# Raw features as keys and values in a five-layer graph kernel, with the projections moved to the queries and to the results

### Which function is being tuned?

```python
# layer 1 (called "first" or "_1" in the kernel)
type_sum = adj @ x
h = x @ W_sa
s_left, s_right = h @ a_sa[0, :Hd], h @ a_sa[0, Hd:]
e = where(adj != 0, exp(-leaky_relu(s_left[:, None] + s_right[None, :], 0.01)), 0)
attn = e / (e.sum(1) + 1e-5)
x_a = attn @ h                                  # h is the projected x
x_b = adj @ (x @ W_gcnb) + b_gcnb
out = sigmoid(attn_a * x_a + attn_b * x_b)      # attn_a, attn_b: two gates per node

# layer 2
q, k, v = x @ Wq.T + bq, x @ Wk.T + bk, x @ Wv.T + bv
out = softmax(q @ k.T * scale + adj + adj) @ v

# layers 3 and 4, one W (256 x 512) each
Wh, Ws = split(x @ W, 2)
out = leaky_relu((softmax(Wh @ Ws.T) * adj) @ Wh + x, 0.01)
```

### What does the change do?

- Layers 3 and 4: `(x Wh)(x Ws)^T` is computed as `(x M) x^T` with `M = Wh Ws^T`, which TensorE makes once in layer 0 (`both_weights`). Keys are the raw transposed features, loaded from DRAM; ScalarE copies out the high part and GpSimd subtracts for the low part. `prep` is gone from these layers, and the last group of the layer before ends inside the first score pairs.
- Layers 2, 3 and 4: values are the raw features, loaded from DRAM in three chunks (groups 0-1, 2-4, 5-8) and split by ScalarE and GpSimd; the weighed sum is projected by `w_v` or `Wh` where it was transposed. In layers 3 and 4 the first two chunks are issued from ScalarE's DMA queue, the third from SyncE's. In layer 2 `prep` makes keys only.
- Layer 1: both products use the raw features, and the weighed sum is projected by `W_sa`. The right terms of groups 4 to 8 and the left terms of groups 2 to 8 are made during the pairs. The normalised features are stored to DRAM as well (`h_one`).

The diff, cut to its core:

```diff
+            def load_key(n, g):
+                for i in range(DC):
+                    sp.dma_start(split(keys_of(g, 1)[:, i].bitcast(F32), g), several(ht_mid[n - 1], g)[:, :, i])\
+                      .then_inc(layers[n]["key_in"][g], 16)
...
+        def load_values(engine, n, c):
+            source = {2: h_one, 3: h_mid[1], 4: h_mid[2]}[n]
+            g0, g1 = VALUE_CHUNKS[c]
+            of_c = slice(blocks_to(g0), min(blocks_to(g1), NB))
+            engine.dma_start(values[:, of_c, 1, :].bitcast(F32), source[of_c].rearrange("b p d -> p b d"))\
+              .then_inc(layers[n]["value_in"][c], 16)
...
@@ SyncE, attend
+                    if n == 2 and p + LEAD in (1, 3, 5):
+                        load_values(sp, 2, (p + LEAD) // 2)
...
-                    if n < 4 and p == PAIRS - 8:
-                        ...
-                        for staging in range(GROUPS - 2):
-                            stage_ht(n + 1, staging)
+                    if n < 4 and 0 <= p - (PAIRS - LEAD + 4) < GROUPS - 2:
+                        key_group = p - (PAIRS - LEAD + 4)
+                        sp.wait_ge(*s.at("stored", 16 * STORES[n] * (key_group + 1)))
+                        load_key(n + 1, key_group)
                 if n < 4:
                     sp.wait_ge(*s.at("stored", 16 * STORES[n] * (GROUPS - 1)))
-                    stage_ht(n + 1, GROUPS - 2)
+                    load_key(n + 1, GROUPS - 2)
                 store_group(n, GROUPS - 1)
                 sp.wait_ge(*s.at("stored", 16 * STORES[n] * GROUPS))
                 if n < 4:
-                    stage_ht(n + 1, GROUPS - 1)
+                    load_key(n + 1, GROUPS - 1)
+                    load_values(sp, n + 1, 2)
...
@@ TensorE, layer 1
-            for g in range(GROUPS):
-                prep_1(g)
-                if g == 0:
-                    turn_h(phases[0], *end)
-            pe.wait_ge(first["prep_lo"], NB)
+            for g in range(4):
+                right(g)
+                if g < 2:
+                    left(g)
+            pe.wait_ge(first["right_out"], 4)
+            turn_h(phases[0], *end)
+            pe.wait_ge(first["left_out"], 2)
...
-                multiply_1(att_ps, values2, att_hi, att_lo, p, first["att_mm"])
+                multiply_1(att_ps, att_hi, att_lo, p, first["att_mm"])
+                if g == 0 and 1 <= step < GROUPS - 4 + 1:
+                    right(step + 3)
+                if step == 8 and g + 2 < GROUPS:
+                    left(g + 2)
...
@@ TensorE, turn_att (turn_out in the same way, with weights[:, o, MIX_AT[n]:MIX_AT[n] + D])
-                    mm = pe.transpose(bank[:, o * P:(o + 1) * P], att_t[:, o, k * P:(k + 1) * P], ident[:])
+                    mm = pe.matmul(bank[:, 0:D], att_t[:, o, k * P:(k + 1) * P], weights[:, o, 0:D], start=(o == 0),
+                                   stop=(o == DC - 1))
...
@@ TensorE, scores and multiply of layers 2 to 4
+                if n > 2 and g == 0:
+                    pe.wait_ge(*s.at("key_lo", group_of(2 * step + 1) + 1))
...
+                if g == 0:
+                    pe.wait_ge(*s.at("value_lo", group_of(2 * step + 1) + 1))
                 pe.wait_ge(*s.at("lo_done", p + 1))
...
@@ TensorE, attend and the layers
                 query(n, 0)
+                if n > 2:
+                    for k in range(GB[last]):
+                        turn_out(n - 1, last, k)
...
+                    if n > 2 and q == 3:
+                        for k in range(GB[last]):
+                            turn_new_h(n - 1, last, k)
...
-                for g in range(GROUPS):
-                    prep(n, g)
-                    ...
                 if n == 2:
+                    for g in range(GROUPS):
+                        prep(n, g)
+                        ...
+                    pe.wait_ge(*s.at("prep_lo", UNITS))
...
@@ ScalarE
+            KEYS_AT = {0: 5, 1: 6, 3: 7, 9: 8}
+            VALUES_AT = {4: 0, 5: 1, 6: 2, 10: 3, 11: 4, 12: 5, 13: 6, 14: 7, 15: 8}
...
+                    if n > 2 and q in KEYS_AT:
+                        key_hi_part(n, KEYS_AT[q])
...
+                    if q in VALUES_AT:
+                        value_hi_part(n, VALUES_AT[q])
+                    if n < 4 and 0 <= p - (PAIRS - 6) < 5:
+                        key_hi_part(n + 1, p - (PAIRS - 6))
...
                 out_copy(n, GROUPS - 1)
+                if n < 4:
+                    load_values(act, n + 1, 0)
+                    load_values(act, n + 1, 1)
...
@@ GpSimd, attend
-                for p in range(-LEAD, PAIRS):
+                if n > 2:
+                    key_lo_part(n, 0)
+                    key_lo_part(n, 1)
+                    if n == 3:
+                        for k in range(GB[-1]):
+                            rstd_of(GROUPS - 1, k)
+                    for g in range(2, 8):
+                        key_lo_part(n, g)
+                for g in range(3):
+                    value_lo_part(n, g)
+                if n > 2:
+                    key_lo_part(n, 8)
+                value_lo_part(n, 3)
+                value_lo_part(n, 4)
+                for p in range(-4, PAIRS):
                     g, step = divmod(p, STEPS)
+                    if p < 0:
+                        value_lo_part(n, p + 9)
                     if 0 <= p + 1 < PAIRS:
                         lo_part(n, p + 1)
```

More of the change, by code:

```diff
@@ L92, in done_blocks @@
     return 3 * g + k + 1
-UNITS = sum(DC + -(-nb // 2) for nb in GB)
+UNITS = DC * GROUPS
 STORES = {2: 3, 3: 2, 4: 1}
+STORES_1 = 3
 def each(value):
@@ L153, in turn_order @@
                 order.append(("h", g - 1, step - H_STEP[n]))
-    order += [("out", GROUPS - 1, k) for k in range(GB[-1])]
-    if n < 4:
-        order += [("h", GROUPS - 1, k) for k in range(GB[-1])]
+    if n == 4:
+        order += [("out", GROUPS - 1, k) for k in range(GB[-1])]
     return order
@@ L162, with chunk_of, group_of @@
 TURN_OF = {n: {use: t for t, use in enumerate(TURN_ORDER[n])} for n in (2, 3, 4)}
+VALUE_CHUNKS = [(0, 2), (2, 5), (5, GROUPS)]
+def chunk_of(g):
+    return next(c for c, (_, end) in enumerate(VALUE_CHUNKS) if g < end)
+def group_of(block):
+    return block // 3
 def wait_past(engine, semaphore, value):
@@ L418, in graph_layers, with left_bank, right_bank @@
         sum_1_ps = ps[:, 6, 0:MAXW]
-        left_ps = ps[:, 7, 0:MAXW]
+        m_ps = ps[:, 0:2, :]
+        def left_bank(g):
+            return ps[:, g if g < 2 else 7, 0:GW[g]]
+        def right_bank(g):
+            return ps[:, (2, 3, 7, 6)[g] if g < 4 else 7, 0:4 * GB[g]].rearrange("p (b c) -> p b c", c=4)
         def misc_bank(g, k):
@@ L429, in cols_of, with staged, out_bank, h_bank @@
             return slice(blocks_to(g) * P, blocks_to(g) * P + GW[g])
-        def staged(n, g):
-            if n == 2 and g < GROUPS - 2:
+        def staged(g):
+            if g < GROUPS - 2:
                 return stage_2[:, g]
[L435 to L439, removed]
+            part = left_row[:, (g - GROUPS + 2) * 2 * MAXW:(g - GROUPS + 3) * 2 * MAXW]
+            return part.rearrange("p (b c n) -> p b c n", c=DC, n=P)
         def split(row, g):
             return row.rearrange("p (b n) -> p b n", n=P)
[L445 to L452, removed]
-        def prep_units(g):
-            return [("key", 0), ("key", 1)] + [("value", k) for k in range(0, GB[g], 2)]
-        UNIT0 = [4 * g for g in range(GROUPS)]
+        def out_bank(n, g, k):
+            return ps[:, 5 + k, :] if n < 4 and g == GROUPS - 1 else turn_bank(n, ("out", g, k))
+        def h_bank(n, g, k):
+            return ps[:, 5 + k, :] if g == GROUPS - 1 else turn_bank(n, ("h", g, k))
+        def keys_of(g, part):
+            return keys[:, :, part, blocks_to(g) * P:blocks_to(g) * P + GW[g]]
+        KEY_AT, QUERY_AT = D, 2 * D
+        MIX_AT = {2: 0, 3: D, 4: 0}
+        def prep_units(g):
+            return [("key", 0), ("key", 1)]
+        def load_values(engine, n, c):
[4 more added lines that the diff above has]
+              .then_inc(layers[n]["value_in"][c], 16)
+        UNIT0 = [DC * g for g in range(GROUPS)]
         block = ctx.enter_context(nc.Block())
@@ L586, in _ @@
                 sp.dma_start(tile, array).then_inc(first["wts_in"], 16)
+            for i in range(2):
+                sp.dma_start(m_in[:, i], w_stack_t[i].rearrange(rows_of, p=P)).then_inc(first["m_in"], 16)
             by_chunk = (ADJ_FIRST, NCH)
@@ L688, in load_base_1 @@
             def load_base_1(g):
-                wait_past(sp, first["stored"], 32 * g)
+                wait_past(sp, first["stored"], 16 * STORES_1 * g)
                 sp.dma_start(x_1[:, 0:GB[g]], several(x_mid[0], g)).then_inc(first["base_in"], 16)
@@ L694, in store_1 @@
                 sp.dma_start(several(ht_mid[1], g), hto_1[:, 0:GB[g]]).then_inc(first["stored"], 16)
+                sp.dma_start(several(h_one, g), h_1[:, 0:GB[g]]).then_inc(first["stored"], 16)
```

(115 more changed lines are left out.)

300 lines of the change are left out of this document (155 added, 145 removed).

### What does the profiler show before the change?

How to read it: one execution, slowest core, us unless ns; L and a number is a source line. 1 busy time by engine, 2 the same in 40 slices (tenths; PEclk the granted TensorE clock), 3 DMA queues, 4 the chain that set the end, 5 groups by cost and what they waited for, 6 DMA issues and landing times. The chain is left out here.

```text
span 2806.5 us, 43574 instructions
## 1 busy us (share of the span) xinstructions
PE 2646.0 (94%) x15160; PEld 2491.0 (89%) x15160; DVE 2033.5 (72%) x3868; ACT 1552.9 (55%) x2827; POOL 1917.4 (68%) x1270
## 2 busy tenths in 40 slices
PE   3999988999999999999999899999999899999997
PEld 3777777999999978999999789999999689999996
DVE  7888885787777858777777647666677456766676
ACT  4777755566666642444444545656666345556564
POOL 4555533888788823878888707777778228878897
PEclk9999998999999999999999999999999999999999
DMA  4444443233333414334333213333334313333333
GB/s 162 155 157 160 149 157 121 91 102 104 106 108 101 124 58 142 96 113 133 109 123 94 97 44 96 107 108 107 108 107 134 116 46 102 107 114 115 115 108 105
DMA packets 176187, 315.90 MB, mean 113 GB/s; under 512 B 13792, under 2 KB 115552, under 8 KB 172640
## 3 DMA queue, kind: packets, MB, share of 16 engines
q1 hardware_dynamic: 175968, 313.13, 35.6%
HBM read 275.59 MB, written 37.49 MB: 112 GB/s over the span
## 5 line engine op out<-in xcount | busy, mean ns | idle before, releaser
L2093 POOL TENSOR_TENSOR wts_lo<-ring,wts_hi 128x768 fp32r<-128x768 f32 (+1 forms) x351 | 631.2, 1799 | 256.0 <-ACT wts_hi L1376 255.3
L2101 POOL TENSOR_TENSOR ring<-ring,top_m 128x768 f32<-128x768 f32 (+1 forms) x321 | 587.3, 1830 | 242.6 <-ACT top_m L1365 242.6
L1002 PE MATMUL ps<-wts_hi,values 128*128 128x384 f32 (+1 forms) x1404 | 489.0, 348 | 26.9 <-POOL wts_lo L2093 23.8
L1376 ACT ACTIVATE wts_hi<-ring 128x768 fp32r<-128x768 f32 (+1 forms) x351 | 288.1, 821 | 386.4 <-PE ps L1006 375.0
L967 PE MATMUL ps<-q_hi,keys 128*128 128x384 f32 (+1 forms) x1404 | 477.9, 340 | 10.0 <-DVE q_lo L1818 4.7
L1004 PE MATMUL ps<-wts_lo,values 128*128 128x384 f32 (+1 forms) x1404 | 469.4, 334 | 0.0
L1006 PE MATMUL ps<-wts_hi,values 128*128 128x384 f32 (+1 forms) x1404 | 469.1, 334 | 0.0
L968 PE MATMUL ps<-q_lo,keys 128*128 128x384 f32 (+1 forms) x1404 | 467.0, 333 | 0.0
L969 PE MATMUL ps<-q_hi,keys 128*128 128x384 f32 (+1 forms) x1404 | 466.9, 333 | 0.0
L1854 DVE TENSOR_TENSOR ps<-ps,ring 128x384 f32<-128x384 f32 (+1 forms) x648 | 354.9, 548 | 58.6 <-ACT ring L1345 23.7
L1881 DVE TENSOR_TENSOR ring<-ps,adj_ring 128x768 f32<-128x768 f32 (+1 forms) x234 | 216.2, 924 | 151.3 <-ACT ps L1356 146.1
(11 more groups left out here) (197 smaller groups left out, 5851.3 us busy)
## 6 DMA issues: line engine op xcount, KB each, us to landing
adj_ring<-in_adj_t SPq DMA_DIRECT2D x312, 384.0 KB, 3.1
adj<-in_adj_t SPq DMA_DIRECT2D x104, 384.0 KB, 3.1
row_in<-in_adj SPq DMA_DIRECT2D x26, 1024.0 KB, 5.2
row_in<-in_adj SPq DMA_DIRECT2D x26, 640.0 KB, 4.0
adj_ring<-in_adj_t_end SPq DMA_DIRECT2D x39, 256.0 KB, 3.1
ht_g<-ht_mid SPq DMA_DIRECT2D x24, 384.0 KB, 4.2
ht_mid<-hto_g SPq DMA_DIRECT2D x16, 384.0 KB, 4.8
ring<-ht_mid SPq DMA_DIRECT2D x16, 384.0 KB, 5.5
```

Of the source, the lines that this page charges most:

```text
L1002: pe.matmul(bank, values[:, jb, 0, of_d], hi[:, u, 0:wide], start=(jb == 0), stop=False, skip_group_check=True)
L1376: act.activation(wts_hi[:, t % 2, :, 0:GW[t // STEPS]], slot_of(t), ACT.Copy).then_inc(s["hi_done"], 1)
L2093: nc.gpsimd.tensor_tensor(wts_lo[:, t % 2, :, 0:wide], slot_of(t), wts_hi[:, t % 2, :, 0:wide].bitcast(F32), ALU.subtract)\
L2101: nc.gpsimd.tensor_tensor(slot_of(t), slot_of(t), top_m[:, None, 0:GW[g]].broadcast_to((P, 2, GW[g])), ALU.subtract).then_inc(s["subbed"], 1)
```

### How long did it take before?

| what | before |
|---|---|
| median of 3 runs | 2807.61 us (2807.38 to 2807.71) |
| profiled execution, its own time | 2808.25 us |
| span of the profiled execution | 2806.5 us |
| TensorE matmul busy | 2646.0 us, 94% |
| VectorE busy | 2033.5 us, 72% |
| GpSimd busy | 1917.4 us, 68% |
| ScalarE busy | 1552.9 us, 55% |
| mean granted TensorE clock | 0.992 |

### What happened to the run time?

Change in run time: -1.7%.

| what | before | after |
|---|---|---|
| median | 2807.66 us (4 runs, 2807.38 to 2811.78) | 2762.1 us (4 runs, 2760.18 to 2763.65) |
| ratio | | 0.9834, 95% interval 0.9817 to 0.9851 |
| span of the profiled execution | 2806.5 us | 2758.9 us |

The account below looks back on a forecast made before the run. TensorE was taken to bound the kernel in its serial projection stages: 136 us saved, less 21 for projecting results, 18 for late first multiplies and 12 for chains and tails, gives 85 us less, 2723 us; 8 in 10 between 2692 and 2760.

Parts of the forecast that it names:

- the projection stages that led into layers 3 and 4: Layers 3 and 4: both projections of all groups vanish from TensorE's serial path, 48.1 us of value and 44.3 us of key matmuls.
- some 0.2 us more for each of 104 blocks, 21 us: Where weighed sums were transposed: projecting them instead adds some 0.2 us for each of 104 blocks, 21 us back.
- ahead of layer 1 the projected features, 24.7 us: Stage ahead of layer 1: the projected features are no longer made, 24.7 us of serial TensorE time saved.
- The late first multiply: Layers 2, 3 and 4: GpSimd's four value parts ahead of the first weight parts delay the first multiply about 6 us, 18 in all.
- The 12 us for chains and tails: Last group's features normalised, turned, stored and loaded with less cover in layers 1 and 2, longer tails in 2 and 3: 12 us.
- the 19.3 of the forecast: Layer 2: the value projections vanish from TensorE's serial path, 19.3 us saved.

### Why was the prediction wrong on the size?

The forecast was 85 us less, 2723 us; 45.6 us less were measured, 2762.1 us. Faster was right, and so was the reason: the projection stages that led into layers 3 and 4 were serial TensorE time, and they are gone.

**The main cause of the outcome.** From the last multiply of one layer to the first score of the next, 52.5 us became 5.2 us in both places, 94.7 us less. More than half of that, 58.7 us, is paid back by work that the change put between the multiplies of the layers, where the forecast had put 21. First of all this is the projection of the results: with transposes put back in its place, and nothing else changed, the kernel took 2716.5 instead of 2762.1 us. With the score terms of layer 1 left out of its passes as well, 51.0 of the 58.7 us were gone.

**The step that failed: the projection of the results at "some 0.2 us more for each of 104 blocks, 21 us".** The unit was right, 0.215 us for a 256-wide instruction; the count was wrong. The forecast priced two instructions for a block, one for each of its two matmul calls. An fp32 matmul call runs as two instructions (the trace has 312 for the 78 blocks of layers 2 to 4), so a block has four, 0.86 us, where two transposes had taken 0.22 us: 0.64 us more. It stood in the row that the 0.22 us were taken from: its twelve instructions for the values of a group are four for each of three blocks. With two tiles of type fp32r in place of the fp32 sums and weights, the same two calls were two instructions and 0.24 us, and a middle group of layer 3 went from 63.19 to 61.32 us; so it is the type that costs, not the place. In 0.43 us a call has 1032 clock cycles at the 2.4 GHz that were granted there, four for each of 256 columns. The Trainium skill's page "FP8 and Floating Point Precision", section "TensorE Precision Notes", says "True FP32: 4 passes through PE array"; the trace agrees.

**A second step: "ahead of layer 1 the projected features, 24.7 us".** The stage did shrink by 21.0 us, but the right and left score terms, which had been made in it, mostly went into the passes of layer 1 and were left out of the sum. With the terms of the later groups left out, layer 1's passes took 550.3 instead of 559.6 us. With the projection's price on top, layer 1 lost 22.3 us in its passes, more than its stage had gained. Nor is the stage TensorE's any more: in 18.1 of the 27.0 us that are left it stands still for the low part of the first `adj` tile (6.7 us before). ScalarE had waited 10.6 us for that tile to be loaded, and SyncE issues the load at 434.6 us, behind the store and the loads of the last features in its order. This was read from the trace and not tried apart.

**Why the transposes gave back 45.6 and not 104 x 0.64 = 67 us.** Most of the difference lies in layer 1. Between its first and last multiply 24 blocks are turned, 15 us at 0.64 each, but with the transposes back its passes became only 2.0 us shorter. TensorE's wait there for VectorE's reading of the block before grew from 10.1 to 15.2 us, and in five groups its granted clock stood at 1.2 GHz for 3.4 us behind that wait, which it did not in the changed kernel; a group with such a stretch took 64.60 instead of 63.08 us, 7.6 us in all. Of the 8 us that are missing in layers 2 to 4, half lie in one late group of layer 4 with 6.8 us at 1.2 GHz.

**What held.** The late first multiply, forecast at 18 us for three layers, came to 15.4 (6.8, 4.3 and 4.3). In layers 3 and 4 the cause is the one named, GpSimd's order: with four of its operations moved to VectorE the stretch ahead of the first multiply fell from 10.8 to 7.8 us in both layers, and the kernel took 2753.74 us. The forecast had all four just ahead of the first weights; one is done before a wait of GpSimd's of 8.8 us, and three delay the multiply. In layer 2 only 2.7 us of the 6.8 are of that kind; 4.1 us come earlier, where VectorE waits three times for the loads of `adj` (1.7, 1.1 and 1.9 us), among which SyncE now issues those of the values; the kernel before has no such waits there. This was read from the traces and not tried apart. The 12 us for chains and tails have no one counterpart in the trace, but one chain is seen: ahead of layer 2 the keys of the last group wait 7.2 us for its features to come back from DRAM, and that stage gave 10.4 us instead of the 19.3 of the forecast.

**Not forecast at all.** The values of layers 3 and 4 come in time because two of the three loads are issued by ScalarE, ahead of the last group's store: with all three behind that store in SyncE's order (for layer 3 at 1638.4 instead of 1617.6 us) the kernel took 2784.83 us, 22.7 us more. An earlier place in SyncE's order was not tried. The Trainium skill's page "DMA: Bandwidth & Descriptors", section "Issuing engines are not separate DMA queues", says that issuing on several engines will only save the time on the sequencer it takes to initiate the DMA. The run shows a larger effect: what is saved is also the wait that stands ahead of the load in the other engine's order, here 9.3 us for the first values in layer 3.

By layers, then, the gain is that of layers 3 and 4. Up to layer 2's first multiply the changed kernel had won nothing (1104.4 us after the start, 1103.5 before).

### What carries over to other kernels?

Moving a projection behind a reduction pays where a whole serial stage vanishes; count what returns in instructions, not in calls, because an fp32 matmul call is two instructions and a transpose one. A stage that is removed has by-products (here the score terms), and each of them has to be put somewhere and priced; and what it was covering (here the first load of `adj`) becomes the next wait. Place loads, and the copies that wait for them, by the order of the engine that issues or reads them: an early copy in an in-order engine holds back everything behind it, even where its result is needed much later.

### What did the runs show of the hardware that was not expected?

TensorE's clock fell at places where it had just waited, and not each time. In the profiled execution of the changed kernel the granted clock was at 1.2 GHz for part of the time around the first multiplies of layers 2, 3 and 4; ahead of that of layer 3 TensorE had waited 3.4 us for GpSimd. Windows of it (length, busy time of each engine with instruction counts, granted clock as a share of 2.4 GHz, DMA share, GB/s):

```profile
1104.00:1110.00 6.00, 5.65 (x23) 5.68 (x24) 3.67 (x7) 2.10 (x3) 6.00 (x5) 0.72 0.23 71
1672.00:1676.00 4.00, 3.23 (x10) 3.26 (x11) 2.08 (x4) 0.82 (x1) 4.00 (x3) 0.57 0.30 98
2239.00:2246.00 7.00, 5.38 (x17) 5.42 (x18) 4.97 (x8) 2.50 (x5) 7.00 (x5) 0.51 0.30 79
```

The same places with four of GpSimd's low parts of the values moved to VectorE in layers 3 and 4:

```profile
1104.00:1110.00 6.00, 5.97 (x34) 6.00 (x35) 3.71 (x7) 2.29 (x3) 6.00 (x4) 1.00 0.25 68
1667.00:1671.00 4.00, 3.48 (x21) 3.18 (x20) 3.90 (x6) 2.59 (x5) 4.00 (x3) 1.00 0.41 112
2230.00:2237.00 7.00, 6.47 (x37) 6.17 (x36) 6.79 (x11) 4.67 (x8) 7.00 (x5) 1.00 0.39 114
```

The first of these lies in layer 2, which the edit does not touch: its first group took 60.30 us at the lower clock and 58.79 us without it, so 1.5 us is what such a stretch costs or spares by chance. In layers 3 and 4 the shorter wait ahead of the first multiply and the clock that stayed up go together; whether the one brought the other is open.

In layer 1 the same is seen behind waits of equal length. At the end of each of its first eight groups TensorE waits for VectorE: 1.23 us in seven of them in the changed kernel, 1.87 us with the results turned back by transposes, and 1.87 us in the kernel before. Behind these eight waits the clock fell to 1.2 GHz for 3.4 us five times with the transposes, once in the kernel before, and never in the changed kernel. One of the places, in the changed kernel and with the transposes:

```profile
795.00:802.00 7.00, 6.01 (x33) 5.83 (x33) 6.13 (x12) 5.15 (x9) 4.74 (x4) 1.00 0.28 90
```

```profile
791.50:798.50 7.00, 5.96 (x26) 5.96 (x27) 5.65 (x11) 5.17 (x9) 4.60 (x4) 0.76 0.31 100
```

The mean granted clock was 0.985 to 0.986 in all four executions with the transposes and 0.990 to 0.992 in those of the changed kernel, which speaks for such stretches in each of the four. What decides between a wait that is followed by such a stretch and one that is not is open.
